# The experts stage with each group's rounded products ahead of its float32 products, two gated tiles and four gate stages

## Chip, cores and metric

The kernel runs on one core of one Trainium2 chip. The metric is the device time in microseconds (us) of one execution; a kernel's time is the median of several runs.

## What is computed

The reference is a small two-layer network on 128 images and 128 short texts: a wavelet tokenizer makes 64 tokens an image, 32 text tokens are appended (96 tokens of width 64 each), and then follow a convolution, a mixture of experts, an attention and a second mixture, each on the layernorm of `h` and added to `h`. Only the first mixture of experts is touched:

```
logits = tokens @ router_w.T ; probs = softmax(logits)
rw, re = top_k(probs, 2) ; rw = rw / sum(rw)            # two of eight experts
combine = zeros(N, 8) with rw at re
out = tokens
for e in range(8):
    h = gelu(tokens @ w1[e] + b1[e])
    out = out + combine[:, e] * (h @ w2[e] + b2[e])
```

`tokens` is the layernorm of `h`, and the result is added to `h`. The layernorm that the following attention needs is made in the same stage.

## The kernel before

The kernel is a sequence of blocks: `front`, `convolution`, `route`, `experts`, `attention`, `last_layer`. Between two blocks all engines wait for each other. Inside a block every engine has an instruction stream of its own, in the order in which its function issues it, and the streams are tied by semaphores alone. Nothing reorders the work but this hand-written order.

`experts` works on 32 groups of 4 images (`GT` = 384 columns of tokens). All eight experts are computed for every token, as four chunks `c` of two experts (128 hidden units). For one group g the work is:

- `up` (L876, L878): a chunk of hidden units, two products with rounded (fp32r) operands, `up_high` and `up_low`, each 128*128 weights over 384 columns, into `ps_up[c % 2]`. Only two such banks exist, so chunk c waits until ACT has read chunk c-2 (`activated`).
- spread (L884): the gates of the group, brought from DRAM by SP (L829) into `gate_stage`, are spread over the 128 hidden units by one more rounded product into `ps_gate[c]`. It waits until DVE has read `ps_gate[c]` of the group before.
- gelu (L919, ACT): `ps_up` to `hidden`. Gate product (L952, DVE): `gated` = `hidden` times `ps_gate`.
- `down` (L857 for the bias, L862): float32 products, 128*64 weights over 192 columns. Two halves of the images go to the two halves of the array, and each product has two records, so the bias has 4 records and each chunk 4, 20 in all for a group. The last adds to `downed`.
- copy (L939, ACT): `ps_down` to `expert_sum`. turn_back (L903, PE): two transposes into `ps_misc`. add (L966, DVE): `h += ps_misc`.
- The layernorm of the new `h`: sum (L86) and centre (L91) on DVE, square (L97) on ACT, power (L102) on DVE, rstd (L108, L111) on POOL, scale (L117) on DVE into `ln_out`.
- turn (L893, PE): two transposes of `ln_out` into `ps_misc` too; evacuation (L929, ACT) to `ln_turned`. SP stores `ln_out` (L834) and `ln_turned` (L840, two DMAs).

These steps are spread over five passes of a software pipeline. `run_bodies` issues passes 0 to 5 one by one, passes 6 to 31 in a loop of two passes (q = 0, 1), and passes 32 to 36 one by one. `body(g, ...)` of each engine does in pass g, in this order:

- PE: the first half of down(g-1) (bias, chunks 0 and 1); up and spread of chunk 0; turn(g-4); up and spread of chunk 1; the second half of down(g-1); up and spread of chunks 2 and 3; turn_back(g-2).
- ACT: gelu 0; evacuation(g-4); square(g-3); gelu 1, gelu 2; copy(g-1); gelu 3.
- DVE: gate 0; power(g-3); gates 1, 2; add(g-2); scale(g-3); sum(g-2), centre(g-2); gate 3.
- SP: load of the gates of g, once down(g-2) has read its bias (`biased`); store of `ln_out` of g-4; store of `ln_turned` of g-5.

There is one `gated` tile, one `hidden`, two `gate_stage` tiles and two of each layernorm tile. Sixteen warm-up products (L909) run on PE ahead of pass 0.

Of the kernel before, what the change touches and what calls it, by code (L numbers as in the profile page):

```python
# [15 lines left out]
T = 96  # L16
# [8 lines left out]
CH = NE * D // 128  # L25
HID = 256
# [751 lines left out]

def experts(nc, sb, pb, sem, A, P):

    with ExitStack() as tmp:
# [5 lines left out]
        xt = [scratch(f"ln3_turned{i}", [128, GT // 2]) for i in range(2)]  # L789
# [4 lines left out]
        hidden = scratch("hidden", [128, CH * GT])  # L794
        gated = scratch("gated", [128, CH * GT])
        gate = [scratch(f"gate_stage{i}", [128, GT], F32R) for i in range(2)]
        y = [scratch(f"expert_sum{i}", [128, GT // 2]) for i in range(2)]
        ps_up = [pb(f"ex_up{i}", [128, 512]) for i in range(2)]
        ps_gate = [pb(f"ex_gate{i}", [128, 512]) for i in range(CH)]
        ps_down = pb("ex_down", [128, 512])  # L800
        ps_misc = pb("ex_misc", [128, 512])
        upped = sem("ex_upped")
        gate_loaded = [sem(f"ex_gate_loaded{i}") for i in range(2)]
        gate_cleared = sem("ex_gate_cleared")
        gate_spread = sem("ex_gate_spread")
        activated = sem("ex_activated")
        gated_ready = sem("ex_gated")
        downed = sem("ex_downed")
        biased = sem("ex_biased")
        copied = sem("ex_copied")  # L810
        turned_back = sem("ex_turned_back")
        updated = sem("ex_updated")
# [3 lines left out]
        RUN = (0, NG + 4, 6, NG - 1)  # L816
        WARM_UP = 16

        with nc.Block() as block:
            @block.sync  # L820
            def _(sp):

                gates = P["gates"].rearrange("(m r) n -> r m n", r=2 * NE)

                def body(g, q, edge):
                    if within(edge, 0):
                        if at_least(edge, 0, 2):
                            sp.wait_ge(biased, g - 1)
                        sp.dma_start(gate[q][0:2 * NE, :].bitcast(F32).rearrange("r (b t) -> r b t", t=T),  # L829
                                     gates[:, q * GB:(q + 1) * GB, bass.ds((g - q) * (T // 2), T)]  # L830
                                     ).then_inc(gate_loaded[q], 16)
                    if within(edge, 4):
                        sp.wait_ge(L.normed, g - 3)
                        sp.dma_start(P["xn_dram"][:, bass.ds((g - 4) * GB * D, GB * D)], xn[q][:, :]  # L834
                                     ).then_inc(xn_stored[q], 16)
                    if within(edge, 5):
                        sp.wait_ge(evacuated, g - 4)
                        to = P["xt_dram"][:, bass.ds((g - 5) * GT, GT)].rearrange("f (m s t) -> f m s t", s=2, t=T)
                        for s in range(2):
                            sp.dma_start(to[:, :, s, :], xt[1 - q][s * D:(s + 1) * D, :].rearrange(  # L840
                                "f (m t) -> f m t", t=T)).then_inc(xt_stored[1 - q], 16)
                sp.wait_ge(gate_cleared, 2)
                run_bodies(sp, body, *RUN)
                for i in range(2):
                    sp.wait_ge(xn_stored[i], 16 * (NG // 2))
                    sp.wait_ge(xt_stored[i], 32 * (NG // 2))

            @block.tensor
            def _(pe):
                def down(g, q, c, edge):  # L850
                    pe.wait_ge(gated_ready, g * CH + (c + 1))
                    if c == 0:
                        if at_least(edge, 1, 1):
                            pe.wait_ge(copied, g)
                        for s in range(2):
                            rhs = gate[q][:, :].bitcast(F32).rearrange("p (m s t) -> p m s t", s=2, t=T)[:, :, s, :]
                            last = nc.tensor.matmul(ps_down[s * D:(s + 1) * D, 0:GT // 2], P["down_bias"][:, :], rhs,  # L857
                                                    start=True, stop=False)
                        last.then_inc(biased, 1)
                    for s in range(2):  # L860
                        rhs = cols(gated, c).rearrange("p (m s t) -> p m s t", s=2, t=T)[:, :, s, :]
                        last = nc.tensor.matmul(ps_down[s * D:(s + 1) * D, 0:GT // 2],  # L862
                                                P["down"][:, c * D:(c + 1) * D], rhs, start=False, stop=(c == CH - 1))
                    last.then_inc(downed, 1)

                def body(g, q, edge):
                    for c in range(CH):
                        if within(edge, 1) and c % 2 == 0:
                            down(g - 1, 1 - q, c, edge)
                            down(g - 1, 1 - q, c + 1, edge)  # L870
                        if within(edge, 0):
                            n = g * CH + c
                            if edge is None or edge * CH + c >= 2:
                                pe.wait_ge(activated, n - 1)
                            x = P["xs"][:, bass.ds(g * GT, GT)]
                            nc.tensor.matmul(ps_up[c % 2][:, 0:GT], P["up_high"][:, c * 128:(c + 1) * 128], x,  # L876
                                             start=True, stop=False)
                            nc.tensor.matmul(ps_up[c % 2][:, 0:GT], P["up_low"][:, c * 128:(c + 1) * 128], x,  # L878
                                             start=False, stop=True).then_inc(upped, 1)
                            if c == 0:  # L880
                                pe.wait_ge(gate_loaded[q], nth_of_parity(g, q) * 16)
                            if at_least(edge, 0, 1):
                                pe.wait_ge(gated_ready, n - (CH - 1))
                            nc.tensor.matmul(ps_gate[c][:, 0:GT], P["sel"][:, c * 128:(c + 1) * 128],  # L884
                                             gate[q][:, :], start=True, stop=True).then_inc(gate_spread, 1)
                        if c == 0 and within(edge, 4):
                            pe.wait_ge(L.normed, g - 3)
                            if within(edge, 3):
                                pe.wait_ge(updated, g - 2)
                            else:  # L890
                                pe.wait_ge(evacuated, g - 4)
                            for m in range(GB // 2):
                                last = nc.tensor.transpose(ps_misc[:, m * T:(m + 1) * T],  # L893
                                                           xn[q][:, m * 128:(m + 1) * 128], P["ident"][0:T, 0:T])
                            last.then_inc(turned, 1)
                        if c == 3 and within(edge, 2):
                            pe.wait_ge(copied, g - 1)
                            if at_least(edge, 4, 0):
                                pe.wait_ge(evacuated, g - 3)
                            elif at_least(edge, 3, 0):  # L900
                                pe.wait_ge(updated, g - 2)
                            for m in range(GB // 2):
                                last = nc.tensor.transpose(ps_misc[0:T, m * 128:(m + 1) * 128],  # L903
                                                           y[q][:, m * T:(m + 1) * T], P["ident"][:, :])
                            last.then_inc(turned_back, 1)
# [4 lines left out]
                run_bodies(pe, body, *RUN)  # L910

            @block.scalar
            def _(act):
# [8 lines left out]
                def body(g, q, edge):  # L922
                    if within(edge, 0):
                        hidden_chunk(g, 0, edge)
                    if within(edge, 4):
# [3 lines left out]
                        nc.scalar.activation(xt[q][:, :], ps_misc[:, 0:GT // 2], ACT.Copy).then_inc(evacuated, 1)  # L929
                    if within(edge, 3):  # L930
                        norm_square(nc, act, L, g - 3, 1 - q)
                    if within(edge, 0):
                        hidden_chunk(g, 1, edge)
                        hidden_chunk(g, 2, edge)
                    if within(edge, 1):
                        act.wait_ge(downed, g * CH)
                        if at_least(edge, 1, 2):
# [736 lines left out]
```

## Time and profile before

| what | value |
|---|---|
| median of 3 runs | 991.09 us (989.29 to 992.79) |
| the profiled execution | 990.84 us, of it 989.0 us from first to last instruction |
| busy over the whole span | PE 83%, PEld 59%, DVE 65%, ACT 45%, POOL 24% |
| experts stage | from about 267.7 us to 448 us of the span |
| mean granted TensorE clock | 0.892 |

How to read the rows further below. PE is TensorE's products, PEld its weight loads (they overlap PE), DVE is VectorE, ACT ScalarE, POOL GpSimd, SPq the issue of a DMA on SyncE. A timeline row has the start in us, the duration in us (of all xN together where a row merges N instructions), the engine, the line, the operation and output<-input. In square brackets stands how long the engine sat idle before it and what ended that; "issue" means that it waited for nothing that the profile shows. Ends of products are modelled, so steps are read from start to start. A windows row has the stretch, its length, the busy time and count of PE, PEld, DVE, ACT and POOL in that order, the granted clock, the share of DMA time and GB/s. A queue row has packets, megabytes and the share of 16 engines; a DMA row the count, the size and the median us from issue to landing.

### The profile page before, as it was taken

The numbers are of one execution on the slowest core, as the hardware profiler recorded it, in microseconds if no ns is written. First come the engines' busy times: TensorE is split into PE (matmuls) and PEld (weight loads), VectorE is DVE, ScalarE is ACT, GpSimd is POOL, SyncE is SP. The second block draws the span as 40 slices with busy tenths as digits, with TensorE's granted clock in tenths as the row PEclk, the third lists the DMA queues.
The fourth block names the chain that finished last, engine by engine and source line by source line (L and its number), as shares of the span: only waits on it lengthen the run. The fifth ranks groups of instructions, "written<-read, shape, count | busy, mean of one in ns | idle before, by whom it ended". The sixth has DMA issues, their size and how long they took to land. (4 is left out here: it accounts for less than half of the span.)

```text
span 989.0 us, 19714 instructions
## 1 busy us (share of the span) xinstructions
PE 817.9 (83%) x5464; PEld 588.1 (59%) x5464; DVE 639.7 (65%) x1476; ACT 445.8 (45%) x997; POOL 232.4 (24%) x333
## 2 busy tenths in 40 slices
PE   5992164662299999966999999999996999999996
PEld 5651163552277777742454454454444999999996
DVE  0128878996557777762555555555554777777776
ACT  0003403441155555533556556556554555555553
POOL 4105905761002222220111111111111121121222
PEclk9997575555599999986999999999998999999998
DMA  9637101121001111112222222222220011111111
GB/s 165 126 85 146 24 1 49 80 89 40 34 9 46 45 44 43 44 45 72 65 73 62 57 72 63 56 72 63 56 58 18 18 28 28 32 24 32 32 24 32
DMA packets 108962, 53.18 MB, mean 54 GB/s; under 512 B 90145, under 2 KB 105397, under 8 KB 108934
## 3 DMA queue, kind: packets, MB, share of 16 engines
q1 hardware_dynamic: 101332, 50.70, 20.9%
q10 hardware_dynamic: 7090, 2.11, 1.3%
q8 instruction: 15, 0.25, 0.1%
q0 software_dynamic: 512, 0.02, 0.0%
q14 instruction: 13, 0.11, 0.0%
HBM read 30.99 MB, written 15.52 MB: 47 GB/s over the span
## 5 line engine op out<-in xcount | busy, mean ns | idle before, releaser
L108 POOL TENSOR_TENSOR ln_variance<-ln_power,norm_consts 96x4 f32<-96x4 f32 (+2 forms) x88 | 26.2, 298 | 499.4 <-DVE ln_power L102 499.4
L111 POOL TENSOR_TENSOR ln_rstd<-ln_variance,norm_consts 96x4 f32<-96x4 f32 (+2 forms) x88 | 127.9, 1454 | 6.9
L1166 ACT ACTIVATE attn<-at_scores 96x768 f32<-96x768 f32 x128 | 96.4, 802 | 38.2 <-PE at_scores L1090 38.2
L919 ACT ACTIVATE hidden<-ex_up,up_bias 128x384 f32<-128x384 f32 x128 | 73.9, 579 | 74.3 <-PE ex_up L878 56.6
L1090 PE MATMUL at_scores<-xm,x_scored 64*96 64x384 f32 x512 | 99.5, 507 | 3.6 <-issue 3.0
L1204 DVE COPY xm<-at_xm 128x384 f32<-128x384 f32 x64 | 35.7, 557 | 102.0 <-PE at_xm L1076 102.0
L952 DVE TENSOR_TENSOR gated<-hidden,ex_gate 128x384 f32<-128x384 f32 x128 | 70.1, 552 | 42.2 <-ACT hidden L919 20.9
L1097 PE MATMUL at_ax<-attn,x_tokens 96*64 96x384 f32 x512 | 95.3, 493 | 0.0
L1208 DVE COPY attn_x<-at_ax 128x384 f32<-128x384 f32 x128 | 70.7, 555 | 34.6 <-PE at_ax L1097 31.2
L1372 PE MATMUL la_y<-down_low,hidden_high 128*128 128x256 f32 (+1 forms) x384 | 83.0, 298 | 0.0
L1372 PE MATMUL la_y<-down_high,hidden_high 128*128 128x256 f32 (+1 forms) x384 | 77.9, 285 | 0.4 <-DVE hidden_low L1492 0.3
L1372 PE MATMUL la_y<-down_high,hidden_low 128*128 128x256 f32 (+1 forms) x384 | 77.8, 284 | 0.0
L97 ACT ACTIVATE ln_square<-ln_centred 96x256 f32<-96x256 f32 (+2 forms) x88 | 44.8, 509 | 71.7 <-DVE ln_centred L91 71.7
L1516 DVE TENSOR_REDUCE chosen_output<-la_y 128x64 f32<-128x512 f32 x96 | 66.1, 688 | 5.4 <-PE la_y L1391 2.8
L1090 PEld LDWEIGHTS at_scores<-xm,x_scored 64*96 64x96 f32 x512 | 38.0, 161 | 49.0 <-issue 44.6
L117 DVE SCALAR_TENSOR_TENSOR ln_out<-ln_centred,ln_rstd 96x256 f32<-96x256 f32 (+1 forms) x80 | 52.9, 661 | 18.1 <-DVE h L966 7.4
L1372 PEld LDWEIGHTS la_y<-down_high,hidden_high 128*128 128x128 f32 x384 | 61.8, 190 | 1.1 <-DVE hidden_low L1492 0.8
L1076 PE MATMUL at_xm<-x_projected,score 64*128 64x384 f32 x256 | 54.2, 500 | 8.1 <-DMA x_projected<-xt_dram 7.4
L1372 PEld LDWEIGHTS la_y<-down_high,hidden_low 128*128 128x128 f32 x384 | 59.8, 190 | 0.0
L1372 PEld LDWEIGHTS la_y<-down_low,hidden_high 128*128 128x128 f32 x384 | 59.4, 192 | 0.0
L1097 PEld LDWEIGHTS at_ax<-attn,x_tokens 96*64 96x64 f32 x512 | 31.0, 136 | 44.6 <-ACT attn L1166 17.7
L862 PE MATMUL ex_down<-gated,down 128*64 128x192 f32 x512 | 55.3, 333 | 0.4 <-DVE gated L952 0.4
(160 smaller groups left out, 1659.2 us busy)
## 6 DMA issues: line engine op xcount, KB each, us to landing
xs<-ln_stack SPq DMA_DIRECT2D x16, 384.0 KB, 2.6
x_projected<-xt_dram SPq DMA_DIRECT2D x64, 96.0 KB, 2.4
x_scored<-xt_dram SPq DMA_DIRECT2D x64, 96.0 KB, 2.4
image<-in_x SPq DMA_DIRECT2D x8, 441.0 KB
xn_dram<-ln_out SPq DMA_DIRECT2D x32, 96.0 KB, 1.7
xt_dram<-ln_turned SPq DMA_DIRECT2D x64, 48.0 KB, 2.0
x_tokens<-xn_dram SPq DMA_DIRECT2D x32, 96.0 KB, 2.1
h_dram<-h SPq DMA_DIRECT2D x32, 96.0 KB, 2.0
```

The lines of the kernel that those rows point to most:

```text
L111: nc.gpsimd.tensor_tensor(L.rstd[q][:, :], L.variance[q][:, :], consts[0][:, 0:L.nb], ALU.pow).then_inc(L.rstd_ready, 1)
L117: nc.vector.scalar_tensor_tensor(out=out, in0=halves(L.centred[q][:, :], L.nb), scalar=float(D) ** 0.5, in1=over(L.rstd[q][:, :], D), op0= ...
L862: last = nc.tensor.matmul(ps_down[s * D:(s + 1) * D, 0:GT // 2], P["down"][:, c * D:(c + 1) * D], rhs, start=False, stop=(c == CH - 1))
L919: nc.scalar.activation(cols(hidden, c), ps_up[c % 2][:, 0:GT], ACT.Gelu, bias=P["up_bias"][:, c:c + 1]).then_inc(activated, 1)
L952: nc.vector.tensor_tensor(cols(gated, c), cols(hidden, c), ps_gate[c][:, 0:GT], ALU.mult).then_inc(gated_ready, 1)
L1076: last = nc.tensor.matmul(ps_m[:, bank(s)], P["score"][side(s), k * 128:(k + 1) * 128], xp[q][side(s), :], start=True, stop=True)
L1090: last = nc.tensor.matmul(ps_s[b % 2][0:T, bank(s)], x[q][side(s), b * T:(b + 1) * T], mv, start=True, stop=True)
L1097: last = nc.tensor.matmul(ps_x[BANK_OF[b]][side(s), 0:CH * T], xt[q][:, b * D:(b + 1) * D], attn[b][:, s * CH * T:(s + 1) * CH * T], start ...
L1166: nc.scalar.activation(attn[b][:, :].rearrange("p (s n) -> p s n", s=2), ps_s[b % 2][0:T, :].rearrange("p (s n) -> p s n", s=2)[:, :, 0:CH ...
L1208: nc.vector.tensor_copy(ax[q][:, b * CH * T:(b + 1) * CH * T], ps_x[BANK_OF[b]][:, 0:CH * T]).then_inc(kept, 1)
L1372: last = nc.tensor.matmul(ps_y[t][:, 2 * a:2 * a + b - a], h[q][:, tokens], w[:, c * WIDE + a:c * WIDE + b], start=(i == 0), stop=False, s ...
L1516: nc.vector.tensor_reduce(halves(y[q][:, t * D:(t + 1) * D], 2), ps_y[t][:, :].rearrange("p (s n) -> p s n", s=2)[:, :, 0:256].rearrange(" ...
```

## The change

- In PE's pass g the order becomes: up and spread of chunks 0 to 3 of g (twelve rounded products in a row), turn_back(g-2), the whole down(g-1) (twenty float32 records in a row), turn(g-4).
- `gated` becomes two tiles, used by turns, so that the gates of g can be written while down(g-1) still reads. The gate product waits once a group for down(g-2) where it waited four times for down(g-1).
- `gate_stage` becomes four tiles (`RING`); the load for g+2 is issued in pass g, after down(g-2). POOL clears four tiles ahead of the first load where it cleared two. The semaphore `biased` is gone, and `downed` counts once a group.
- ACT's order: gelu 0, gelu 1, square(g-3), gelu 2, gelu 3, copy(g-1), evacuation(g-4).
- DVE's order: sum(g-3), centre(g-3), scale(g-4), gates 0, 1, 2, add(g-2), power(g-3), gate 3.
- SP stores `ln_turned` of g-4, not g-5, in pass g, and rstd on POOL stays at g-3.
- The loop holds four passes (passes 6 to 29, six times round); passes -2 to 5 and 30 to 35 are issued one by one. No arithmetic is added or taken away.

The core of the diff:

```diff
+RING = 4
-        gated = scratch("gated", [128, CH * GT])
-        gate = [scratch(f"gate_stage{i}", [128, GT], F32R) for i in range(2)]
+        gate = [scratch(f"gate_stage{i}", [128, GT], F32R) for i in range(RING)]
+        gated = [scratch(f"gated{i}", [128, CH * GT]) for i in range(2)]
-        RUN = (0, NG + 4, 6, NG - 1)
+        RUN = (-2, NG + 3, 6, NG - 3)
...
+                def load(g, r, edge):
+                    if at_least(edge, -2, RING):
+                        sp.wait_ge(downed, g - (RING - 1))
+                    sp.dma_start(gate[r][0:2 * NE, :].bitcast(F32).rearrange("r (b t) -> r b t", t=T),
+                                 gates[:, (r % 2) * GB:(r % 2 + 1) * GB, bass.ds((g - r % 2) * (T // 2), T)]
+                                 ).then_inc(gate_loaded[r], 16)
...
+                    if within(edge, -2):
+                        load(g + 2, (r + 2) % RING, edge)
                     if within(edge, 4):
                         sp.wait_ge(L.normed, g - 3)
                         sp.dma_start(P["xn_dram"][:, bass.ds((g - 4) * GB * D, GB * D)], xn[q][:, :]
-                    if within(edge, 5):
-                        sp.wait_ge(evacuated, g - 4)
+                        sp.wait_ge(evacuated, g - 3)
...
-                sp.wait_ge(gate_cleared, 2)
+                sp.wait_ge(gate_cleared, RING)
...
+                def spread(g, r, c, edge):
+                    if c == 0:
+                        pe.wait_ge(gate_loaded[r], loads_of(g, r))
+                    if at_least(edge, 0, 1):
+                        pe.wait_ge(gated_ready, (g - 1) * CH + (c + 1))
...
+                def down(g, r, edge):
+                    if at_least(edge, 1, 1):
+                        pe.wait_ge(copied, g)
...
+                    for c in range(CH):
+                        pe.wait_ge(gated_ready, g * CH + (c + 1))
...
+                def turn_back(g, q, edge):
+                    pe.wait_ge(copied, g + 1)
+                    if at_least(edge, 5, 0):
+                        pe.wait_ge(evacuated, g - 2)
...
+                def turn(g, q, edge):
+                    pe.wait_ge(L.normed, g + 1)
+                    if within(edge, 2):
+                        pe.wait_ge(updated, g + 3)
...
+                def body(g, r, edge):
+                    q = r % 2
+                    if within(edge, 0):
+                        for c in range(CH):
+                            up(g, c, edge)
+                            spread(g, r, c, edge)
+                    if within(edge, 2):
+                        turn_back(g - 2, q, edge)
+                    if within(edge, 1):
+                        down(g - 1, (r - 1) % RING, edge)
+                    if within(edge, 4):
+                        turn(g - 4, q, edge)
```

The ACT and DVE bodies of the change, with the waits that are new in kind:

```diff
+                    if within(edge, 0):
                         hidden_chunk(g, 0, edge)
+                        hidden_chunk(g, 1, edge)
+                    if within(edge, 3):
+                        norm_square(nc, act, L, g - 3, 1 - q)
+                    if within(edge, 0):
+                        hidden_chunk(g, 2, edge)
+                        hidden_chunk(g, 3, edge)
+                    if within(edge, 1):
+                        act.wait_ge(downed, g)
...
                     if within(edge, 4):
                         act.wait_ge(turned, g - 3)
...
+                    if c == 0 and at_least(edge, 0, 2):
+                        dve.wait_ge(downed, g - 1)
...
+                    if summed:
+                        norm_sum(nc, dve, L, h_at(g - 3), 1 - q)
+                        norm_centre(nc, dve, L, h_at(g - 3), g - 3, 1 - q)
                     if scaled:
...
+                        norm_scale(nc, dve, L, halves(xn[q][:, :], GB), g - 4, q)
+                    if main:
+                        gate_chunk(g, q, 0, edge)
+                        gate_chunk(g, q, 1, edge)
+                        gate_chunk(g, q, 2, edge)
+                    if within(edge, 2):
                         dve.wait_ge(turned_back, g - 1)
...
+                    if summed:
+                        norm_power(nc, dve, L, g - 3, 1 - q)
...
+                    if main:
+                        gate_chunk(g, q, 3, edge)
```

## Rows read from the trace of the kernel before

**Rows 1.** The page: its first line.

```profile
span 989.0 us, 19714 instructions
```

**Rows 2.** Windows, one pass of the loop, from a first up product to the next.

```profile
342.19:347.24 5.05, 4.90 (x38) 3.75 (x36) 3.94 (x10) 2.84 (x7) 1.20 (x2) 1.00 0.18 44
```

**Rows 3.** Timeline, TensorE in that pass.

```profile
342.19 0.45 PE L876 MATMUL ex_up<-xs,up_high 128*128 x1
342.47 0.34 PE L878 MATMUL ex_up<-xs,up_low 128*128 x1
...
342.83 0.33 PE L893 MATMUL ex_misc<-ident,ln_out 96*128 96x96 f32 x2
...
342.94 0.42 PE L876 MATMUL ex_up<-xs,up_high 128*128 x1
...
343.20 0.34 PE L878 MATMUL ex_up<-xs,up_low 128*128 x1
...
343.37 0.33 PE L884 MATMUL ex_gate<-gate_stage,sel 128*128 128x384 f32 x1
...
343.63 0.52 PEld L862 LDWEIGHTS ex_down<-gated,down 128*64 128x64 f32 x8 [0.24 <-issue]
...
344.44 0.19 PEld L876 LDWEIGHTS ex_up<-xs,up_high 128*128 128x128 f32 x1 [0.28 <-issue]
...
345.59 0.38 PE L903 MATMUL ex_misc<-ident,expert_sum 128*96 128x128 f32 x2
...
346.09 0.23 PEld L857 LDWEIGHTS ex_down<-gate_stage,down_bias 128*64 128x64 f32 x4 [0.37 <-issue]
...
346.46 0.85 PE L862 MATMUL ex_down<-gated,down 128*64 128x192 f32 x8
...
347.24 0.19 PEld L876 LDWEIGHTS ex_up<-xs,up_high 128*128 128x128 f32 x1 [0.28 <-issue]
```

**Rows 4.** Timeline, ACT, DVE and POOL in that pass.

```profile
342.93 0.58 ACT L919 ACTIVATE hidden<-ex_up,up_bias 128x384 f32<-128x384 f32 x1 [1.54 <-PE ex_up L878]
...
344.16 0.41 DVE L102 TENSOR_REDUCE ln_power<-ln_square 96x4 f32<-96x256 f32 x1
...
344.92 1.00 POOL L111 TENSOR_TENSOR ln_rstd<-ln_variance,norm_consts 96x4 f32<-96x4 f32 x1
...
345.65 0.32 ACT L939 ACTIVATE expert_sum<-ex_down 128x192 f32<-128x192 f32 x1
```

**Rows 5.** Timeline, the stage's first group: four chunks without a down between.

```profile
267.74 0.78 POOL L985 MEMSET gate_stage<- 128x384 f32 x2 [39.64 <-POOLq L675]
...
273.91 0.34 PE L876 MATMUL ex_up<-xs,up_high 128*128 128x384 f32 x1
...
274.09 0.34 PE L878 MATMUL ex_up<-xs,up_low 128*128 128x384 f32 x1
...
274.46 1.11 ACT L919 ACTIVATE hidden<-ex_up,up_bias 128x384 f32<-128x384 f32 x2 [5.43 <-PE ex_up L878]
...
275.10 0.19 PEld L876 LDWEIGHTS ex_up<-xs,up_high 128*128 128x128 f32 x1 [0.29 <-ACT hidden L919]
```

**Rows 6.** Timeline, from the last group's first product to the stage's end.

```profile
428.10 0.44 PE L876 MATMUL ex_up<-xs,up_high 128*128 x1
...
436.54 0.42 DVE L117 SCALAR_TENSOR_TENSOR ln_out<-ln_centred,ln_rstd 96x256 f32<-96x256 f32 x1 [0.51 <-POOL ln_rstd L111]
...
443.86 0.42 DVE L117 SCALAR_TENSOR_TENSOR ln_out<-ln_centred,ln_rstd 96x256 f32<-96x256 f32 x1 [1.49 <-POOL ln_rstd L111]
...
444.68 2.54 SPq L840 DMA_DIRECT2D xt_dram<-ln_turned  x4
444.96 0.33 ACT L929 ACTIVATE ln_turned<-ex_misc 128x192 f32<-128x192 f32 x1 [3.04 <-PE ex_misc L893]
```

**Rows 7.** DMA queues and issues over the whole span.

```profile
q8 instruction: 15, 0.25, 0.1%
...
gate_stage<-gates_dram SPq DMA_DIRECT2D x32, 24.0 KB, 1.8
```

More of the change, by code:

```diff
@@ L776, in at_least, with run_rings @@
     return edge is None or edge - shift >= low
+def run_rings(eng, body, first, last, steady_first, steady_last):
+    assert (steady_last - steady_first + 1) % RING == 0
+    for g in range(first, steady_first):
+        body(g, g % RING, g)
+    with eng.Fori(0, (steady_last - steady_first + 1) // RING) as i:
+        for k in range(RING):
+            body(i * RING + (steady_first + k), (steady_first + k) % RING, None)
+    for g in range(steady_last + 1, last + 1):
+        body(g, g % RING, g)
 def experts(nc, sb, pb, sem, A, P):
+    GH = GT // 2
     with ExitStack() as tmp:
@@ L849, in _ @@
             def _(pe):
-                def down(g, q, c, edge):
-                    pe.wait_ge(gated_ready, g * CH + (c + 1))
-                    if c == 0:
-                        if at_least(edge, 1, 1):
-                            pe.wait_ge(copied, g)
-                        for s in range(2):
[L856 to L863, printed above, removed]
-                    last.then_inc(downed, 1)
@@ L866, in body @@
[L866 to L905, printed above, removed]
@@ new lines, in up @@
+                def up(g, c, edge):
+                    if at_least(edge, 0, 1) or c >= 2:
+                        pe.wait_ge(activated, g * CH + (c - 1))
+                    x = P["xs"][:, bass.ds(g * GT, GT)]
+                    nc.tensor.matmul(ps_up[c % 2][:, 0:GT], P["up_high"][:, c * 128:(c + 1) * 128], x,
+                                     start=True, stop=False)
+                    nc.tensor.matmul(ps_up[c % 2][:, 0:GT], P["up_low"][:, c * 128:(c + 1) * 128], x,
+                                     start=False, stop=True).then_inc(upped, 1)
@@ new lines, in turn_back @@
+                def turn_back(g, q, edge):
+                    pe.wait_ge(copied, g + 1)
+                    if at_least(edge, 5, 0):
+                        pe.wait_ge(evacuated, g - 2)
+                    elif at_least(edge, 3, 0):
+                        pe.wait_ge(updated, g)
+                    for m in range(GB // 2):
+                        last = nc.tensor.transpose(ps_misc[0:T, m * 128:(m + 1) * 128],
+                                                   y[q][:, m * T:(m + 1) * T], P["ident"][:, :])
+                    last.then_inc(turned_back, 1)
@@ new lines, in turn @@
+                def turn(g, q, edge):
+                    pe.wait_ge(L.normed, g + 1)
+                    if within(edge, 2):
+                        pe.wait_ge(updated, g + 3)
+                    else:
+                        pe.wait_ge(evacuated, g)
+                    for m in range(GB // 2):
+                        last = nc.tensor.transpose(ps_misc[:, m * T:(m + 1) * T], xn[q][:, m * 128:(m + 1) * 128],
+                                                   P["ident"][0:T, 0:T])
+                    last.then_inc(turned, 1)
@@ L940, in body @@
[L940 to L942 removed]
+                        nc.scalar.activation(xt[q][:, :], ps_misc[:, 0:GH], ACT.Copy).then_inc(evacuated, 1)
+                run_rings(act, body, *RUN)
             @block.vector
             def _(dve):
[L946 to L953 removed]
```

129 lines of the change are left out of this document (55 added, 74 removed).

## Prediction, made before the changed kernel was built or run

> **What bounds the kernel now.** I read the page first, then the experts stage pass by pass. The profiled execution took 990.84 us, of which 989.0 lie between its first and last instruction [rows 1]; it stands 0.25 us under the median of 991.09, so a saving worked out in its trace is taken off as it is. Only the experts stage is changed. A windows row over one pass of its loop [rows 2] is to show that one engine is full: PE is busy 4.90 us of 5.05 at a granted clock of 1.00 (2.4 GHz), DVE 3.94, ACT 2.84, POOL 1.20. But a busy PE is not a PE at its pace, so the next view is the timeline of PE in that pass [rows 3], read from start to start.
>
> It shows the pace and four breaks in it. Undisturbed, rounded products follow each other every 0.17 us (343.20 to 343.37). The float32 records go in pairs: eight of them, from 346.46, are followed by the next weight load at 347.24, 0.78 us later; 0.29 of that is the change back to the rounded ones (the weight load stood idle for 0.28), which leaves 0.49 for three steps, 0.163 a pair. The breaks are these. From the last rounded product at 343.37 to the first float32 weight load at 343.63 pass 0.26 us, 0.09 over the pace. At 344.44 and 347.24 the weights of the rounded product come 0.29 after the last pair began, 0.13 over the pace, and the second product follows after 0.28 (342.19 to 342.47), 0.11 over. At 345.59 two transposes begin, and the bias starts only at 346.09, 0.50 later: PE waits for ACT's copy, which ends at 345.65 + 0.32 = 345.97 [rows 4], because ACT issues it behind gelu 2. So a pass pays about 0.23 twice, 0.09 once and about 0.2 for the copy.
>
> **Step 1: twelve rounded products in a row.** A pass begins at U, the first `up_high`. Behind transposes the second product comes 0.26 later (342.94 to 343.20 [rows 3]), so chunk 0 takes 0.61 and chunk 1, at 0.175 a product, 0.52: U+1.13. Now nothing lies between chunk 1 and chunk 2, which needs gelu 0 to have emptied its bank; today half a `down` covers that wait. Gelu 0 begins 0.46 after the `up_low` began (342.47, 342.93 [rows 3, 4]); in the first group, the one place where four chunks run without a `down` between, from its start at 274.46 to chunk 2's weights at 275.10 pass 0.64 [rows 5]. With 0.04 for the loop's waits chunk 2 starts at 0.26 + 0.46 + 0.64 + 0.04 = U+1.40, 0.27 late. Then 0.28 + 0.17 + 0.17 to chunk 3, 0.35 to its spread and 0.17 more: turn_back at U+2.54. The new stall is thus 0.27 plus 0.11 for the restart. Its bounds: at least 0.14 in all (with the 0.37 from 274.09 to 274.46 [rows 5], gelu 0 at U+0.63, chunk 2 at 1.27), at most 0.05 more than taken.
>
> **Step 2: turn_back and the whole down.** The copy that turn_back(g-2) and the bias need was issued at the end of ACT's pass before, some 2 us earlier: that wait goes. Left are two transposes 0.11 apart and one change of kind: 0.31 in place of 0.50, bounds 0.26 (the change at 343.37 alone) and 0.50 (all of it stays) [rows 3]. Bias at U+2.85. Ten pairs at 0.163 have their last at U+4.32 to 4.34. All four `gated` chunks it reads were written in the pass before, into a tile that DVE doesn't overwrite now; the second tile costs nothing, it only takes away waits.
>
> **Step 3: turn, and the next pass.** One change back, 0.29: turn at U+4.63. From the first of two transposes to the next `up_high` today pass 0.11 (342.83 to 342.94), with their weights loaded ahead; behind the change these can't be, and a full restart would cost 0.28. I take 0.19, the middle. **The new pass is 4.82 us, against 5.05**, a saving of 0.23. With all low bounds it is 4.82 - 0.13 - 0.05 - 0.08 = 4.56, with all high ones 4.82 + 0.05 + 0.19 + 0.10 = 5.16.
>
> **What is moved, and its cover.** Turn waits at the end of PE's pass for scale(g-4) and add(g-2); behind it stand the next group's twelve products, and ACT's evacuation waits for it. By the steps above gate 2 ends near U+3.3 and add near U+3.7; the turn comes at 4.63, so 0.9 us cover it. ACT's copy and evacuation now close its pass; behind them stand the next gelus. Evacuation starts some 0.45 after turn, and ends near U+5.4; the next gelu 0 is due at 4.82 + 0.72 = U+5.54: cover 0.1. DVE now has scale ahead of gate 0. From power's start to rstd's end pass 344.16 to 345.92 [rows 4], and 0.14 go by until scale; with power at U+3.75 scale runs from 5.65 to 6.07, and gate 0 of the next pass is due 0.1 after gelu 0 (5.54 + 0.58), at 6.2: cover 0.15. Without either cover chunk 2 or the gates slip by that much. SP issues the gate load two passes ahead, behind the stores of the pass before; a landing takes 1.8 us [rows 7] of the 9.6 to spare. POOL clears two more tiles, 0.78 us more at the start [rows 5], beside the warm-up that lasts until 273.9.
>
> **The first passes.** The stage's first product is at 273.91 [rows 5], the last group's first at 428.10 [rows 6]. The 25 passes before that one at 5.05 begin at 301.8, so passes 0 to 5 take 27.9 today. New: pass 0 has no `down`, 2.48 (until gelu 2 has emptied its bank); pass 1 no transposes, 4.35; passes 2 and 3 no turn, 4.56 each; 4 and 5 are unrolled, 4.73 each: 25.4 together, 2.5 saved. The 25 passes after it save 25 x 0.23 = 5.8. So the last group begins 8.3 us sooner.
>
> **The tail.** From 428.10 to the last evacuation at 444.96 pass 16.9 us, to the last pair of stores (four issues from 444.68 take 2.54, the last two begin at 445.95) 17.9 [rows 6]. Today each of the last passes waits for one layernorm chain, scale to scale 3.66 us (436.54 to 443.86 in two [rows 6]), since power follows only after the next turn. In the new order power(30) stands ahead of sum(31), so two such rounds are some 2.3 to 2.6 long, and the last store no longer waits behind one held back a pass. Against that, down(30) lies wholly behind the last group's products, where half of it was done. Step by step with the same durations the last stores begin at U+15.0: 2.9 saved, bounds 1.5 and 4.
>
> **Sum.** 2.5 + 5.8 + 2.9 = 11.2 us, 991.1 - 11.2 = **980.0**. The bounds of the pass alone give -6.5 and +8.5 (25 x 0.26, 25 x 0.34), 973.5 and 988.5.
>
> **Rivals.**
> *The breaks stay* (the change doesn't do what it says). Transposes now stand at both ends of the float32 run. If each end costs as much as today's two, or the gelu wait eats what the breaks gave back, the pass stays at 5.05 and only the first passes and the tail gain: 985.5. For it: the new stall of 0.38 is as large as what two breaks cost. Against: the copy wait goes too, and transposes inside today's rounded run cost only 0.11 [rows 3]. Chance 0.12.
> *The breaks cost less*, all low bounds: 973.5. Chance 0.08.
> *DVE takes the bound, and the kernel is slower.* Place: DVE's chain scale, gates 0 to 2, add, power, then POOL, then scale again, with nothing of DVE to fill POOL's time beyond gate 3, sum and centre. Its price by rows: 0.42 + 3 x 0.55 + 0.41 for the run, 1.90 from power's start to scale: 4.4 us. It decides from 4.82 on. If DVE keeps its idle 1.11 of today (5.05 - 3.94 [rows 2]) on top, the pass is 5.5, and 25 x 0.46 = 11.5 less the 5.4 of the ends is 6 us slower: 997. It takes a pass over 5.4 to come out slower by what can be told. Against: the waits of DVE today are for PE and ACT, in whose time the chain has slack. Chance 0.05.
> *The longer loop is loaded anew each time round.* PE's loop holds 72 products and weight loads a pass, so four passes have 288 and the instructions between them. The queue of 16 KB loads shows 15 in the whole span [rows 7], while the kernel's three loops, by their bounds in the code, go round 40 times: loops of two passes are not loaded anew. If one of four were, five returns at about a landing of 1.8 us [rows 7] give 9 us back: 989. Chance 0.05. The Trainium skill, "Runtime: NRT & Kernel Launch", section "Instruction fetch mechanics", speaks against the change here: instructions come in blocks of 16 KiB (256 instructions), prefetch is sequential, and a taken branch to a block that is no longer held stalls until it is fetched; two blocks are held, or more on TensorE by the same section. By that rule a loop of over 288 may reach over more blocks than today's; the trace of before agrees only that shorter loops stay held.
>
> **How the numbers follow.** The forecast has 0.70. A measurement of this kernel tells about 0.3%, 3 us, from no change. Faster: 0.70, the low bounds' 0.08 and most of the first rival (0.08) = 0.86. Same: the rest of that rival and the reloading, 0.08. Slower: DVE and what I haven't seen, 0.06. The range runs from the low bounds, 973, to the high ones, 988; outside lie DVE, the reloading and the outer edges, under 0.2.
>
> **What would show it.** Right: up products 4.7 to 4.95 apart in the loop; no idle between `down` chunks; PE idle for ACT's gelu ahead of chunk 2, near 0.3; the bias right behind turn_back; scale to scale near 2.5 in the tail. Wrong: a pass over 5.05, DVE's gate 0 waiting for scale, a gap at every fourth pass, or gelu 0 waiting for the evacuation.

## The result, and the profile after

| | before | changed |
|---|---|---|
| median (4 runs each) | 990.44 us (989.29 to 992.79) | 974.84 us (974.51 to 975.67) |
| span of the profiled execution | 989.0 us | 972.7 us |
| ratio | | 0.9841, 95% interval 0.9821 to 0.9861 |

The kernel is 15.6 us faster; 980.0 was forecast, with a range of 973 to 988. The two spans differ by 16.3 us. Cut at the first product of each stretch, they go as follows; the third and fourth columns are a second trace of each of the two kernels (runs f1 and f2 below).

| stretch, us | before | changed | before, again | changed, again |
|---|---|---|---|---|
| up to the first product of the stage | 273.91 | 272.39 | 273.01 | 272.60 |
| passes 0 to 5 | 27.85 | 25.29 | 27.83 | 25.29 |
| passes 6 to 30 | 126.34 | 119.07 | 126.34 | 119.10 |
| last group's first product to attention's first | 24.20 | 21.04 | 24.12 | 21.08 |
| attention | 307.84 | 308.83 | 307.86 | 308.80 |
| last block | 228.86 | 226.08 | 228.87 | 226.45 |

The three stretches of the experts stage give 13.0 us of the 16.3, where 11.2 were forecast. Their sum is surer than its parts: in the kernel before, half of down(g-1) stands ahead of a group's first product, and now all of it stands behind, so about 1.1 us (pass 0 takes 3.57 before and 2.47 now) change over from the first stretch to the tail. The 2.4 to 2.8 us of the last block had no term in the forecast at all.

The changed kernel's windows: one pass of the loop, 24 passes (6 to 29), and the whole stage up to attention's first product.

```profile
340.57:345.33 4.76, 4.71 (x38) 3.67 (x38) 3.95 (x10) 3.08 (x8) 1.19 (x3) 1.00 0.19 47
297.68:412.06 114.38, 113.19 (x866) 88.40 (x866) 94.40 (x217) 73.70 (x169) 28.70 (x49) 1.00 0.19 47
272.39:437.79 165.40, 152.48 (x1153) 118.06 (x1152) 126.38 (x288) 98.59 (x224) 38.38 (x64) 0.97 0.18 44
```

The first row answers to [rows 2]: 4.76 us against 5.05, with the same work on PE. The second gives the mean, 114.38 / 24 = 4.766. TensorE timeline of that pass (its weight loads among the products), to be set against [rows 3]:

```profile
340.57 0.42 PE L872 MATMUL ex_up<-xs,up_high 128*128 x1
340.83 0.34 PE L874 MATMUL ex_up<-xs,up_low 128*128 x1
...
341.53 0.34 PE L882 MATMUL ex_gate<-gate_stage,sel 128*128 128x384 f32 x1
341.92 0.19 PEld L872 LDWEIGHTS ex_up<-xs,up_high 128*128 128x128 f32 x1 [0.37 <-ACT hidden L944]
...
343.08 0.38 PE L905 MATMUL ex_misc<-ident,expert_sum 128*96 128x128 f32 x2
343.39 0.55 PE L889 MATMUL ex_down<-gate_stage,down_bias 128*64 128x192 f32 x4
343.77 1.47 PE L894 MATMUL ex_down<-gated,down 128*64 128x192 f32 x16
345.17 0.20 PEld L916 LDWEIGHTS ex_misc<-ident,ln_out 96*128 96x128 f32 x2 [0.28 <-issue]
...
345.33 0.42 PE L872 MATMUL ex_up<-xs,up_high 128*128 x1
```

Four breaks of before have become three: the wait for gelu 0 ahead of chunk 2 (0.37), the change into the float32 run (343.08 to 343.39), and the change out of it (0.28). Sixteen `down` records run without a stop. ACT and DVE in the same pass, with what closes ACT's previous pass, answer to [rows 4]:

```profile
340.52 0.33 ACT L961 ACTIVATE expert_sum<-ex_down 128x192 f32<-128x192 f32 x1 [1.58 <-PE ex_down L894]
340.91 0.33 ACT L966 ACTIVATE ln_turned<-ex_misc 128x192 f32<-128x192 f32 x1
341.28 1.11 ACT L944 ACTIVATE hidden<-ex_up,up_bias 128x384 f32<-128x384 f32 x2
...
341.20 0.42 DVE L118 SCALAR_TENSOR_TENSOR ln_out<-ln_centred,ln_rstd 96x256 f32<-96x256 f32 x1 [0.18 <-POOL ln_rstd L112]
...
343.74 0.41 DVE L996 TENSOR_TENSOR h<-h,ex_misc 96x256 f32 x1
```

The copy is now done 2.2 us before turn_back wants it. The evacuation ends at 341.24, gelu 0 begins at 341.28, 0.45 behind its product (0.46 before): the thin cover held. In this pass 0.04 us of it are left; over the loop 0.04 to 0.05 and 0.13 take turns, and the 0.45 is the same in run a3 below, where at least 0.13 is left. The tail, to be set against [rows 6]:

```profile
416.75 0.42 PE L872 MATMUL ex_up<-xs,up_high 128*128 128x384 f32 x1
...
424.83 0.42 DVE L118 SCALAR_TENSOR_TENSOR ln_out<-ln_centred,ln_rstd 96x256 f32<-96x256 f32 x1 [0.67 <-POOL ln_rstd L112]
...
427.83 0.42 DVE L118 SCALAR_TENSOR_TENSOR ln_out<-ln_centred,ln_rstd 96x256 f32<-96x256 f32 x1 [0.67 <-POOL ln_rstd L112]
...
430.07 0.42 DVE L118 SCALAR_TENSOR_TENSOR ln_out<-ln_centred,ln_rstd 96x256 f32<-96x256 f32 x1 [1.49 <-POOL ln_rstd L112]
...
431.52 1.24 SPq L858 DMA_DIRECT2D xt_dram<-ln_turned  x2
...
437.79 1.01 PE L1101 MATMUL at_xm<-x_projected,score 64*128 64x384 f32 x2 [6.67 <-DMA x_projected<-xt_dram]
```

The last three layernorms follow each other in 3.0 and 2.2 us where [rows 6] has 3.66, and the last pair of stores begins 14.8 us after the last group's first product (17.9 before).

### The profile page after: what moved, and what is told of

Its sections match the earlier page's. It is cut to its first block and busy times, and to the rows that moved or that the text cites. A ratio compares the mean times of both kernels' runs of the same rounds, so it can differ in the third digit from the quotient of the medians.

```text
span 972.7 us, 19364 instructions
## 1 busy us (share of the span) xinstructions
PE 812.0 (83%) x5464; PEld 585.3 (60%) x5464; DVE 639.8 (66%) x1476; ACT 452.9 (47%) x997; POOL 233.2 (24%) x335
## 5 line engine op out<-in xcount | busy, mean ns | idle before, releaser
L944 ACT ACTIVATE hidden<-ex_up,up_bias 128x384 f32<-128x384 f32 x128 | 69.5, 579 | 8.8 <-PE ex_up L874 6.5
L1465 ACT ACTIVATE marks<-logits_now,largest_logit 128x8 fp32r<-128x8 f32 x96 | 28.9, 301 | 52.0 <-DVE largest_logit L1530 52.0
```

What stands on the lines that cost most here:

```text
L944: nc.scalar.activation(cols(hidden, c), ps_up[c % 2][:, 0:GT], ACT.Gelu, bias=P["up_bias"][:, c:c + 1]).then_inc(activated, 1)
```

## The experiments

The diffs are shortened to what matters: conditions for the first and last passes are left out, calls are abbreviated, what stands in <> is described, and a change that all engines share is shown for one. The theory of the prediction: the pass gains because the copy's wait goes (0.50 to 0.31 us ahead of the bias), while the break saved by grouping and the new wait for gelu 0 nearly cancel; the rest comes from a shorter fill and drain of the pipeline. Rival readings: the gain is that of grouping itself; the four-pass loop has a part in it; the second gated tile is a mere convenience. All ratios are against the kernel before on the same chip. Line numbers are those of each kernel.

**a2: the copy alone.** The kernel before, with ACT's copy ahead of gelu 2.

```diff
 hidden_chunk(g, 1, edge)
-hidden_chunk(g, 2, edge)
 <copy of g-1>
+hidden_chunk(g, 2, edge)
 hidden_chunk(g, 3, edge)
```

> The kernel before with one edit: ACT issues the copy of down(g-1) ahead of gelu 2 instead of behind it. It does the whole computation. Theory (the wait for the copy at the bias is 0.19 us of each pass of 5.05, and nothing else is late there): the bias follows turn_back after 0.31 instead of 0.50, the pass is 4.86, 25 passes give 4.8 us, the time is about 985.5. Rival (the breaks between rounded and float32 products are the gain, and the copy wait only stands in for another): the pass stays at 5.05, the time at 990.4.

Measured: 983.86 us, ratio 0.9934 (0.9917 to 0.995). The window over 24 passes, and the timeline of PE in one of them:

```profile
299.74:415.94 116.20, 116.20 (x866) 86.18 (x864) 91.75 (x216) 70.89 (x168) 28.87 (x48) 1.00 0.19 46
```

```profile
341.88 0.38 PE L903 MATMUL ex_misc<-ident,expert_sum 128*96 128x128 f32 x2
...
342.19 0.20 PEld L857 LDWEIGHTS ex_down<-gate_stage,down_bias 128*64 128x64 f32 x4 [0.18 <-issue]
```

The pass is 4.842 us, and 0.31 lie between turn_back and bias where [rows 3] have 0.50. So moving one ACT instruction gives 0.21 of the pass's 0.29 us. All the rest of the change gives the pass only 0.08 more. What it adds is mostly at the ends: from a2 to the changed kernel the stage shortens by 171.98 - 165.40 = 6.6 us; cut as in the table above, 25 passes give 2.0 of it, the first six 1.6 and the tail 3.0. Grouping isn't what does that: a3 and c1 below have `down` in halves again, and their tails are 21.45 and 21.41 (24.00 in a2, 21.04 in the changed kernel), their first six passes 25.99 and 25.81 (26.93 and 25.29). Which other part of the change shortens the ends is not separated.

**a3: the changed kernel with `down` in halves again,** the first between chunks 1 and 2, turn_back ahead of the second.

```diff
-for c in range(CH): up(g, c); spread(g, r, c)
-turn_back(g - 2); down(g - 1)
+for part in range(2):
+    for c in (2 * part, 2 * part + 1): up(g, c); spread(g, r, c)
+    if part == 1: turn_back(g - 2)
+    down(g - 1, part)
 turn(g - 4)
```

> The changed kernel with the grouping alone undone: PE issues chunks 0 and 1, the first half of down(g-1), chunks 2 and 3, turn_back, the second half of down, turn. Everything else (two gated tiles, four gate stages, loop of four, the orders of ACT, DVE and SP) stays as changed. Theory (the two breaks that grouping removes, about 0.33, and the wait for gelu 0 that it lays bare, about 0.37, cancel): last pair of the first half at U+2.04, chunk 2 at 2.33, turn_back at 3.47, turn at 4.56, the pass 4.72 against 4.77, the time 973.5, within 2 us of the changed kernel. Rival (grouping is what pays): the pass is 5.05 to 5.10, the time 982 to 984.

Measured: 984.3 us, ratio 0.9948 (0.9931 to 0.9965), 121.66 / 24 = 5.069 a pass. The theory missed and the rival's number came, so the trace has to say for what reason. The window over 24 passes, and the timeline with the top of a new round of the loop, DVE's gate 2 and add, and PE's turn behind the second half:

```profile
297.80:419.46 121.66, 119.20 (x865) 88.61 (x865) 91.67 (x217) 74.94 (x169) 28.79 (x49) 1.00 0.18 44
```

```profile
338.48 0.19 PEld L872 LDWEIGHTS ex_up<-xs,up_high 128*128 128x128 f32 x1 [0.48 <-issue]
...
342.21 0.55 DVE L979 TENSOR_TENSOR gated<-hidden,ex_gate 128x384 f32<-128x384 f32 x1 [1.27 <-PE ex_gate L882]
...
342.68 0.41 DVE L999 TENSOR_TENSOR h<-h,ex_misc 96x256 f32 x1
...
343.21 0.20 PEld L918 LDWEIGHTS ex_misc<-ident,ln_out 96*128 96x128 f32 x2 [0.35 <-issue]
```

The trace points to add and not to the breaks. Turn also waits for add, which needs turn_back; here only half a `down` lies between, and add ends at 342.68 + 0.41 = 343.09, 0.12 before the turn's weights, and so in every pass of the loop. The 1.0 us of cover that the grouped order has is gone. Add itself begins as gate 2 ends (342.21 + 0.55), so DVE's order holds it too. And PE's instruction stream, held at that wait, reaches the loop's end late: its branch comes 0.1 us behind the turn's last weight load, where in the changed kernel it comes 0.8 ahead of it. So every fourth pass is 0.42 us longer (5.39 to 5.41 against 4.97), with PE idle for "issue" at the top of the loop (338.48).

**c1: a3 with turn_back ahead of the first half, and DVE's add and power ahead of gate 2.** If a3's loss is add's lateness, it must go; if it is the breaks, it must stay.

```diff
-    if part == 1: turn_back(g - 2)
+    if part == 0: turn_back(g - 2)
...
-gate_chunk(g, q, 2)
 <add of g-2, power of g-3>
+gate_chunk(g, q, 2)
 gate_chunk(g, q, 3)
```

> As a3_split (down(g-1) in two halves again, one between chunks 1 and 2), but turn_back stands ahead of the first half and DVE does add and power ahead of gate 2, so that turn no longer waits for add. Theory (the breaks that grouping saves and the wait for gelu 0 cancel; what a3_split lost was turn's wait for add, and the loop's return that it laid bare): the pass is 4.73 to 4.78 without one in four longer, the time 973.5 to 976. Rival (the two more breaks are what a3_split lost, about 0.3 a pass): the pass stays at 5.0 or above, the time at 981 to 985.

Measured: 977.52 us, ratio 0.9865 (0.9848 to 0.9882). The window over 24 passes:

```profile
299.27:414.31 115.04, 115.04 (x866) 87.66 (x866) 92.23 (x217) 74.64 (x169) 28.86 (x48) 1.00 0.19 47
```

The pass is 4.793, with no fourth pass longer; pass and time are a little above what the theory gave, far from the rival. So add's lateness was a3's loss (the run moves turn_back and add together and doesn't tell what each alone would do), and grouped against split is worth 0.03 us a pass when both have add in time: the saved breaks and the new gelu wait nearly cancel. What grouping does give is the long run of `down` that covers add.

**a4: turn_back into the gelu wait,** between chunks 1 and 2 of the changed kernel.

```diff
-for c in range(CH): up; spread
-turn_back(g - 2)
+for c in range(2): up; spread
+turn_back(g - 2)
+for c in range(2, CH): up; spread
 down(g - 1)
```

> The changed kernel with one edit: turn_back(g-2) stands between chunks 1 and 2, in the wait for gelu 0, instead of between chunk 3 and the bias. Theory (that wait of 0.37 is PE's own loss, and PE still sets the pass): the bias comes 0.24 sooner, the pass is 4.53 against 4.77, the time about 968.6. Rival (another engine's chain, DVE with rstd or ACT's evacuation ahead of gelu 0, stands close behind PE): the pass stays at 4.70 to 4.77, the time at 973 to 975, and the wait ahead of chunk 2 grows or moves to a gate product.

Measured: 969.24 us, ratio 0.979 (0.9774 to 0.9806). The window over 24 passes, and PE's timeline where turn_back now stands:

```profile
297.38:406.53 109.15, 109.15 (x866) 88.53 (x866) 94.39 (x217) 73.83 (x169) 28.75 (x49) 1.00 0.20 49
```

```profile
339.44 0.38 PE L905 MATMUL ex_misc<-ident,expert_sum 128*96 128x128 f32 x2
339.66 0.44 PE L872 MATMUL ex_up<-xs,up_high 128*128 x1
```

4.548 us a pass: the transposes fit where PE was idle, and their own place in the pass is saved.

**b1: no gelu wait at all.** The changed kernel with three `ps_up` banks, taken from `ps_gate`, which keeps three of four.

```diff
-ps_up = [pb(f"ex_up{i}", [128, 512]) for i in range(2)]
-ps_gate = [pb(f"ex_gate{i}", [128, 512]) for i in range(CH)]
+ps_up = [pb(f"ex_up{i}", [128, 512]) for i in range(3)]
+ps_gate = [pb(f"ex_gate{i}", [128, 512]) for i in range(3)]
```

with `c % 3` for the bank, and waits only at chunks 0 and 3.

> The changed kernel with the eight PSUM banks shared out anew: three for up (two before) and three for the spread gates (four before), so that chunk 2 doesn't wait for gelu 0, and chunk 3 waits for gelu 0 and for gate product 0. The order of the work stays. Theory (the wait for gelu 0 costs 0.33 a pass, and PE sets the pass): chunk 2 at U+1.13, bias at 2.49, the pass 4.42 to 4.45, the time about 966. Rival (DVE's chain scale, gates, add, power, rstd, or ACT takes over): the pass is 4.6 to 4.77, the time 970 to 975, with gate products no longer waiting for PE or ACT.

Measured: 967.66 us, ratio 0.9774 (0.9756 to 0.9792), the lowest of all, though its interval overlaps that of a4. The window over 24 passes:

```profile
298.11:406.11 108.00, 108.00 (x867) 90.18 (x866) 94.47 (x217) 71.86 (x169) 28.72 (x49) 1.00 0.21 50
```

4.500 a pass, 4.48 with every fourth 4.56. PE is busy for all 108.00 us, and the gelu wait was worth 4.766 - 4.500 = 0.27. The 0.08 of each fourth pass stands in the first pass behind the loop's return, between the last spread and turn_back (0.28 there, 0.21 in the others). That it is the return's cost is a reading that no run isolates: a4 is busy for all its 109.15 us too and has no longer pass. It explains 0.02 of the miss upward.

**d1: one gated tile in the grouped order,** its gate products each waiting for the `down` chunk before (`downed` counts chunks again).

```diff
-gated = [scratch(f"gated{i}", [128, CH * GT]) for i in range(2)]
+gated = [scratch("gated", [128, CH * GT])] * 2
...
-if c == 0 and at_least(edge, 0, 2):
-    dve.wait_ge(downed, g - 1)
+if at_least(edge, 0, 1):
+    dve.wait_ge(downed, (g - 1) * CH + (c + 1))
```

> The changed kernel with one gated tile instead of two, the gate products waiting for down(g-1) chunk by chunk as before. The order is as changed. Theory (the second tile is what lets twelve rounded products stand ahead of the whole down: without it gate product 0 waits for chunk 0 of a down that comes behind chunk 3, and add, behind gate 2 on DVE, holds turn): gate 0 not before U+3.3, gates 1 and 2 behind it, add near 5.0, turn near 5.4, the pass 5.6 to 5.9, the time 995 to 1003. Rival (the tile only takes away waits that other work hides): the pass at 4.8 to 4.9, the time within 4 us of 974.8.

Measured: 1014.41 us, ratio 1.0244 (1.022 to 1.0268). The window over 24 passes, and DVE and PE in one of them:

```profile
300.62:447.12 146.50, 117.37 (x865) 89.65 (x865) 91.15 (x217) 74.01 (x168) 28.78 (x48) 1.00 0.15 37
```

```profile
340.98 1.48 DVE L976 TENSOR_TENSOR gated<-hidden,ex_gate 128x384 f32<-128x384 f32 x3 [2.02 <-PE ex_down L894]
342.38 0.41 DVE L996 TENSOR_TENSOR h<-h,ex_misc 96x256 f32 x1
...
342.94 0.36 PE L916 MATMUL ex_misc<-ident,ln_out 96*128 96x96 f32 x2 [1.13 <-DVE h L996]
```

6.104 us a pass, more than the theory gave (5.93 to 6.07, every fourth 6.4 with the loop's return). The gates wait 2.02 for `down`, add stands behind them in DVE's order, and PE's turn waits 1.13 for add, at the point where a3 was late. The second tile is what makes the grouped order possible.

**a1: the loop of four alone,** on the kernel before.

```diff
-RUN = (0, NG + 4, 6, NG - 1)
+RUN = (0, NG + 4, 6, NG - 3)
...
-run_bodies(pe, body, *RUN)
+run_rings(pe, body, *RUN)
```

> The kernel before with one edit: its loop holds four passes (6 to 29, six returns) instead of two (6 to 31, thirteen returns). The whole computation, the same order. Theory (returns to the loop's start are hidden, and nothing is loaded anew): the pass stays at 5.05, the stage and the time as before, 990 within 1.5 us; every fourth pass as long as the others. Rival (the longer loop is loaded anew each time round): one pass in four is some 1.8 us longer, five returns, 9 us in all, 999. A side question: the last block, whose code is the same, took 228.9 us in the kernel before and 226.1 to 227.0 in the changed kernel and its variants; if the loop's length (where the later code lies) sets that, it is near 227 here and the time near 988.

Measured: 992.09 us, ratio 1.0003 (0.9992 to 1.0014). The window over 24 passes, and the queue of instruction loads:

```profile
301.45:422.74 121.29, 117.85 (x867) 90.30 (x865) 94.23 (x216) 68.12 (x168) 28.77 (x48) 1.00 0.18 44
```

```profile
q8 instruction: 16, 0.26, 0.1%
```

5.053 a pass, as before, none in four longer; the queue of instruction loads has one more than in [rows 7]. The length of the loop neither gains nor costs here, and the rival in which it is loaded anew falls. The side question has its answer too: the last block took 230.40 us, so the longer loop isn't what shortens it. The Trainium skill, "Runtime: NRT & Kernel Launch", "Instruction fetch mechanics", says that TensorE's store of instructions is the larger one, with room for 2048; no run here has a loop long enough to leave it.

**f1 and f2: both kernels again, for a second trace.** The last block has the same code in all kernels, and its tiles lie at the same addresses in before, a1, d1 and the changed kernel; yet its loop pass was 13.63 to 13.75 us in before, a1, a2 and d1, and 13.50 to 13.54 in the others.

> The kernel before, unchanged, for a second trace of it. So far the last block, whose code no kernel here touches, took 13.63 to 13.75 us per loop pass in the four kernels with one gated tile and 13.50 to 13.54 in the five with two (228.86 against 226.08 us for the block in before and after); its tiles lie at the same addresses in all of them. If the pass belongs to the code of the kernel, this trace shows 13.60 to 13.75 again; if each execution falls into one or the other, it may show 13.50 to 13.54. Experts stage in both cases 178.4 us and a loop pass of 5.05; the time 990.4.

> The changed kernel, unchanged, for a second trace. If the last block's pass belongs to the code, 13.50 to 13.54 us again and about 226 us for the block; if it belongs to the execution, 13.63 to 13.75 is possible too. The start of the experts stage, which so far varied from 271.8 to 273.9 us between executions of kernels with the same code ahead of it, tells in the same way whether the 1.5 us between the first traces of before and after are of the execution. Stage 165.4 us, loop pass 4.77, the time 974.8.

Measured: 989.84 and 975.15 us; the last block's pass 13.65 and 13.52 (the block 228.87 and 226.45, table above). It belongs to the code. The start of the stage doesn't: 0.4 us apart now, 1.5 before.

The first difference within a pass is on DVE. Its first work behind its own branch at the loop's end, `logits_now`, with the idle time ahead of it, in before and in the changed kernel:

```profile
852.92 0.17 DVE L1502 TENSOR_TENSOR logits_now<-la_y,gate_bias 128x8 f32<-128x8 f32 x1 [0.40 <-issue]
```

```profile
851.36 0.17 DVE L1527 TENSOR_TENSOR logits_now<-la_y,gate_bias 128x8 f32<-128x8 f32 x1 [0.29 <-issue]
...
864.91 0.17 DVE L1527 TENSOR_TENSOR logits_now<-la_y,gate_bias 128x8 f32<-128x8 f32 x1 [0.29 <-issue]
```

PE's products up to there stand at the same places of the pass; then marks, their transposes on PE and all the rest are 0.1 us late in before. DVE's instructions between the stage and this loop are the same; only their number ahead of it differs, 696 in the whole program before, 752 now.

**g1 and g2: that number alone.** Instructions that wait for what was long reached, put behind DVE's last work in the stage: 56 in the kernel before, 9 in the changed one (two waits make one instruction).

```diff
 run_bodies(dve, body, *RUN)
+for _ in range(112):
+    dve.wait_ge(activated, 1)
```

> The kernel before, with 56 instructions that only wait for what is long reached put on VectorE behind its last work of the experts stage, where it stands idle for 4.7 us. They bring the number of VectorE instructions of the whole program from 696 to the 752 of the changed kernel. Theory: the last block's pass of 13.5 instead of 13.63 us comes from VectorE's own loop return, whose time from the branch to the first instruction behind it is 182 ns in all kernels with 752 instructions and 279 to 294 ns in those with 696, 761 or 773, so by where the loop lies in VectorE's stream: return 182 ns, pass 13.48 to 13.54, last block 226.0 to 227.0 us, attention 308.2 to 308.8 as in the changed kernel, experts' loop pass 5.05 as before; time 987.5 to 989.5, ratio 0.998 to 0.999. Rival, the second gated tile or the new order of the experts stage: 279 ns, 13.63, 228.9, time 990.4 or up to 1 us above.

> The changed kernel with 9 such instructions in the same place: 761 on VectorE, as in the kernel with one gated tile. Theory: return 294 ns, pass 13.63 to 13.66, last block 228 to 229 us, experts' loop pass 4.77 as in the changed kernel; time 976.5 to 977.5. Rival: 182 ns, 13.50, 226.1 to 226.5, time 974.8.

Measured: g1 989.3 us, ratio 0.9992 (0.998 to 1.0005); g2 976.82 us, ratio 0.9873 (0.9853 to 0.9892), its median 2.0 us over the changed kernel's 974.84. The same instruction in the timeline, and the window of the last block, first of g1 and then of g2:

```profile
852.63 0.17 DVE L1504 TENSOR_TENSOR logits_now<-la_y,gate_bias 128x8 f32<-128x8 f32 x1 [0.29 <-issue]
```

```profile
760.19:987.69 227.50, 214.42 (x1568) 203.35 (x1568) 169.13 (x608) 120.42 (x353) 42.25 (x105) 0.97 0.12 28
```

```profile
852.48 0.17 DVE L1529 TENSOR_TENSOR logits_now<-la_y,gate_bias 128x8 f32<-128x8 f32 x1 [0.41 <-issue]
```

```profile
746.85:974.66 227.81, 213.28 (x1568) 202.04 (x1568) 169.27 (x608) 120.40 (x353) 42.25 (x105) 0.98 0.12 28
```

The pass goes from 13.63 to 13.51 in g1 and from 13.50 to 13.64 in g2, with no change in the stage's pass (5.053, 4.770). So 1.4 to 1.7 us of the gain come from where the last block's loop lies in DVE's stream. The other 1 us lies ahead of that loop's first return on PE (36.1 us from the block's start in before, 36.3 in g1, 35.1 in the changed kernel and in g2) and stays open. In g1 the gain shows in the trace alone: the block is 1.4 shorter, but attention took 309.16 and the stage's tail 24.83, and the time as a whole can't be told from before.

## Why the prediction was right, point by point

- *Step 1, the gelu wait.* The mechanism was right, and the 0.64 as the first group showed it ([rows 5]): gelu 0 at 341.28, chunk 2's weights 0.64 later. Chunk 2 starts at U+1.35 and not at U+1.40; the 0.04 added for the loop's waits wasn't there. Turn_back at U+2.51 (2.54). The lower bound "0.14 in all" is the lateness of chunk 2 alone; with the restart of 0.11 it is 0.25.
- *Step 2, the copy wait.* Bias 0.31 behind turn_back, as taken; a2 shows it alone, 0.21 a pass. From bias to turn 343.39 to 345.17 is 1.78, as taken.
- *Step 3.* Turn to the next `up_high` takes 0.16, not the middle value 0.19. With step 1 this makes 4.766 in place of 4.82.
- *The sum of the stage.* 25 passes saved 7.3 us (5.8 forecast), the first passes 2.6 (2.5), the tail 3.2 (2.9): 13.0 against 11.2. Most of the difference is the 0.05 of the pass, taken 25 times. That is the term that was mis-sized: an allowance of 0.04 and a middle value of 0.03, both on the safe side. (The sum as written gives 979.9, not 980.0.)
- *"The second tile costs nothing, it only takes away waits"* was too small a sentence. d1 prices it at 1.34 us a pass: without it the order loses.
- *The covers.* Add's 0.9 us was real (343.74 + 0.41 against 345.17 is 1.0), and a3 shows what the kernel is when it is gone. Evacuation to gelu 0 was put at 0.1 and is 0.04 to 0.13. Scale no longer waits for anything but POOL (0.18), and ends 0.28 before gate 0 in the pass shown.
- *The rivals.* "The breaks stay" has a true half, which c1 isolates: grouping and the gelu wait nearly cancel. Its 985.5 didn't come because the copy wait went. "The breaks cost less" took low bounds that were not met. DVE didn't take the bound (3.95 busy of 4.76); with the same DVE work a4 and b1 run at 4.55 and 4.50. The longer loop costs nothing (a1).
- *What had no term:* 2.4 to 2.8 us in the last block, of which g1 and g2 put 1.4 to 1.7 down to DVE's loop return. That part of the gain is luck: nothing in the working led to it, and the forecast would have come nearer without it. Attention took 0.9 to 1.0 us more in both traces of the changed kernel, though its pass is no longer; over all kernels it takes 307.6 to 309.2, and why is not settled. The 1.5 us before the stage in the first pair of traces is of the execution.

## What to carry to other kernels

Price the wait that one misplaced instruction of a side engine causes before rewriting the order of the main one: the copy alone gave 6 of the 16 us here, and the new order gave the pass little until its own new wait was filled (a4) or taken away (b1), which was worth another 5.6 and 7.2 us. When work is grouped into long runs, ask of each wait at their edges which run covers it, and of each tile whether the run needs it twice.

## What the runs showed of the hardware

- A loop's return is hidden only as long as the engine's instruction stream runs ahead of its work. In the changed kernel PE's branch comes 0.8 us ahead of the turn's last weight load, and the return shows in no pass; in a3, with a late wait as the last thing of the loop, it comes 0.1 behind and costs 0.42 us each time round. The 0.08 in b1 may be the same thing in small; that is not shown.
- How long a return takes depends on where the loop lies in the engine's stream. On DVE, in the same loop, the idle time ahead of the first work behind it was 0.29 us with 752 instructions in the program, and 0.40 to 0.41 with 696 or 761; adding 9 instructions that do nothing raised the median by 2.0 us in a kernel of 975, 1.4 to 1.7 of them in the traces of that block. A change in one stage can so move the time of another whose code is untouched, and a second trace with such a padding tells it apart. Which positions are the good ones, the runs don't tell.
